# Attention over sixteen images: an earlier copy of the value products' bank, and sixteen passes written out

**Profiler page.** One profiled execution on the slowest core, in us unless ns is written; L12 is line 12 of the kernel. 1 busy time (PEld: TensorE's weight loads), 2 busy tenths in 40 slices (PEclk: granted clock), 3 DMA queues, 4 the chain that ended last, 5 costly groups with the idle time before them and its releaser, 6 DMA issues. The chain is left out here.

```text
span 2689.5 us, 58849 instructions
## 1 busy us (share of the span) xinstructions
PE 2451.9 (91%) x18693; PEld 1304.9 (49%) x18693; DVE 1673.7 (62%) x4869; ACT 1768.1 (66%) x2228; POOL 1419.0 (53%) x1137
## 2 busy tenths in 40 slices
PE   4799999999999999999999974999999999999975
PEld 2334334333433333343343222777777777777754
DVE  5657767766776686687678555555555555555522
ACT  2587777778777777777777752555555555555542
POOL 2434534533543554454355323777777777777750
PEclk9799999999999999999999997999999999999988
DMA  4221112212211211221121344444444444444429
GB/s 98 56 60 38 53 44 59 55 45 58 54 45 50 60 49 43 57 56 52 49 57 51 112 139 157 158 153 174 166 154 162 168 165 157 158 178 157 153 84 334
DMA packets 160582, 276.56 MB, mean 103 GB/s; under 512 B 21828, under 2 KB 129844, under 8 KB 150884
## 3 DMA queue, kind: packets, MB, share of 16 engines
q1 hardware_dynamic: 141908, 245.43, 28.4%
q0 software_dynamic: 13392, 27.97, 2.8%
q10 hardware_dynamic: 5056, 0.42, 0.2%
HBM read 174.07 MB, written 49.69 MB: 83 GB/s over the span
## 5 line engine op out<-in xcount | busy, mean ns | idle before, releaser
L818 ACT ACTIVATE probs<-ps_s 128x1024 f32<-128x1024 f32 x1024 | 1007.9, 1024 | 251.9 <-PE ps_s L717 246.0
L1391 POOL TENSOR_TENSOR h_split<-h_f,h_split 128x512 f16<-128x512 f32 x444 | 551.8, 1243 | 237.7 <-ACT h_f L1368 230.4
L730 PE MATMUL ps_o<-probs,v_aug 128*32 128x512 f32 x4096 | 551.2, 611 | 22.8 <-DVE o_sb L844 21.9
L1364 ACT ACTIVATE h_split<-ps_h,packs 128x512 f16<-128x512 f32 x444 | 305.1, 687 | 391.8 <-PE ps_h L1318 386.0
L1318 PE MATMUL ps_h<-m_xn_t,packs 128*128 128x512 f16 x2220 | 553.7, 380 | 0.5 <-DVE m_xn_t L1453 0.5
L1084 POOL TENSOR_TENSOR inv_norm<-sumsq,minus_half 128x16 f32<-128x16 f32 x128 | 376.2, 2939 | 281.6 <-DVE sumsq L1027 281.1
L1332 PE MATMUL ps_y<-packs,h_split 128*128 128x192 f16 x5328 | 511.9, 245 | 0.6 <-POOL h_split L1391 0.6
L1332 PEld LDWEIGHTS ps_y<-packs,h_split 128*128 128x128 f16 x5328 | 453.1, 97 | 105.1 <-POOL h_split L1391 1.0
L717 PE MATMUL ps_s<-stacks_odd 98*128 98x512 f16 x1024 | 301.5, 386 | 26.8 <-ACT probs L818 13.4
L717 PE MATMUL ps_s<-even 98*128 98x512 f16 x1024 | 300.9, 384 | 13.1 <-ACT probs L818 11.2
L1368 ACT ACTIVATE h_f<-ps_h,packs 128x512 f32<-128x512 f32 x444 | 301.7, 679 | 0.0
(11 more groups left out here) (213 smaller groups left out, 2807.4 us busy)
## 6 DMA issues: line engine op xcount, KB each, us to landing
packs<-expert_pack SPq DMA_DIRECT2D x74, 1635.0 KB, 6.7
even<-heads SPq DMA_DIRECT2D x192, 96.0 KB, 2.3
stacks_odd<-heads SPq DMA_DIRECT2D x192, 96.0 KB, 2.3
tile_rows<-sorted_rows SPq DMA_DIRECT2D x37, 400.0 KB
tokens<-in_x_dram SPq DMA_DIRECT2D x17, 768.0 KB, 5.5
y_in<-y_tokens SPq DMA_DIRECT2D x16, 768.0 KB, 8.6
out_dram<-y_out SPq DMA_DIRECT2D x16, 768.0 KB, 6.7
even<-heads SPq DMA_DIRECT2D x128, 48.0 KB
```

The lines of the kernel that those rows point to most:

```text
L730: mm = pe.matmul(ps_o[32 * j:32 * j + 32, :], v_aug[:, par, m, g * GH + j, :], probs[:, (GH * p + j) % PRING, i * HALF:(i + 1) * HALF], st ...
L818: act.activation(probs[:, u % PRING, :], ps_s[:, u % 2, :, :].rearrange("p f n -> p (f n)"), ACT.Exp).then_inc(s_probs, 1)
L1364: act.activation(h_split[:, n % HSPLIT, 0, :], ps_h[:, n % HBUF, :], ACT.Gelu, bias=bias1(par, slot, k), scale=1.0 / WSCALE)
L1391: pool.tensor_tensor(h_split[:, n % HSPLIT, 1, :], h_f32[:, n % HBUF, :], h_split[:, n % HSPLIT, 0, :], ALU.subtract).then_inc(s_h, 1)
```

**Old kernel.**

- time, median of 3 runs (lowest, highest): 2689.95 us (2688.51, 2692.71)
- the profiled execution: time, span: 2691.2 us, 2689.5 us
- busy TensorE, weight load: 2451.9 us (91%), 1304.9 us (49%)
- busy VectorE, ScalarE, GpSimd: 1673.7 us, 1768.1 us, 1419.0 us
- exponentials `probs<-ps_s` (L818), 1024: 1007.9 us, 1024 ns each
- value products `ps_o<-probs,v_aug` (L730), 4096: 551.2 us busy
- copies `o_sb<-ps_o` (L844), 64: 683 ns each (median)
- instruction queues (q8, q14): 226 packets, 2.74 MB

**Task.**

```python
x = x + _L0_conv_ref(_ln_c(x), ...)            # attention over 1024 tokens, 8 heads of 24, 16 images
t = _to_tokens(x)
t = t + _L0_ffn_ref(_ln_t(t), ...)             # 4 experts, the best 2 of each token
x = _from_tokens(t, x)

# attention
qkv = x_flat @ qkv_w.T + qkv_b
q, k = _l2norm(q), _l2norm(k)
attn = softmax(einsum('bhnd,bhmd->bhnm', q, k) * temperature)
out = einsum('bhnm,bhmd->bhnd', attn, v)
out = out.transpose(0, 2, 1, 3).reshape(B, N, C) @ proj_w.T + proj_b

# experts
masked = probs * mask; masked = masked / (sum(masked) + 1e-09)
h = gelu(einsum('bsd,edh->ebsh', x, w1) + b1)
y = einsum('ebsh,ehd->ebsd', h, w2) + b2
out = einsum('bse,ebsd->bsd', masked, y)
```

**Patch.** VectorE issues the copy of the bank at the beginning of a phase's unit 3 in place of its unit 4 (`TAKE_AT` is read in `dve_image`). Every engine's loop over images 3 to 14 is replaced by the same passes one after the other, with the image number known when the program is written, so that the waits compare with constants. With it goes one load: in the loop image 14 also loaded an image that nobody used (image 0 again), and in image 15 SyncE therefore waits for one load less.

```diff
--- before.py
+++ after.py
@@ -62,7 +62,7 @@
 PHASE = UNITS // 4
 
 PV_UNITS = [GH * p + at for p in range(UNITS // GH) for at in ((6, 7) if p % (PHASE // GH) == 0 else (5, 7))]
-TAKE_AT = 4
+TAKE_AT = 3
 BANKS = 3
 PRING = 8
 QRING = 2
@@ -685,7 +685,7 @@
         if isinstance(img, int) and img == B - 1:
 
             sp.wait_ge(s_job, jobs_before(B - 1))
-            sp.wait_ge(s_x, 16 * (B + 1))
+            sp.wait_ge(s_x, 16 * B)
             sp.wait_ge(s_xn, NT * B)
             sp.wait_ge(s_res, NT // 2 * B)
             for e in range(NE):
@@ -1154,12 +1154,8 @@
         def _(sp):
             sp_image(sp, -1, 1)
             sp_image(sp, 0, 0)
-            sp_image(sp, 1, 1)
-            sp_image(sp, 2, 0)
-            with sp.Fori(0, B // 2 - 2) as i:
-                for k in range(2):
-                    sp_image(sp, i * 2 + 3 + k, 1 - k)
-            sp_image(sp, B - 1, 1)
+            for img in range(1, B):
+                sp_image(sp, img, img % 2)
             sp_image(sp, B, 0)
             sp.wait_ge(mlp.s_pack, 16 * (NE * (NK + 1) + 2 * NE))
 
@@ -1167,36 +1163,24 @@
         def _(pe):
             pe_image(pe, -1, 1, attend=False)
             pe_image(pe, 0, 0)
-            pe_image(pe, 1, 1)
-            pe_image(pe, 2, 0)
-            with pe.Fori(0, B // 2 - 2) as i:
-                for k in range(2):
-                    pe_image(pe, i * 2 + 3 + k, 1 - k)
-            pe_image(pe, B - 1, 1)
+            for img in range(1, B):
+                pe_image(pe, img, img % 2)
             pe_image(pe, B, 0, attend=False)
 
...
```

More of the change, by code:

```diff
@@ L1181, in _ @@
             act_image(act, 0, 0)
[L1182 to L1187, removed]
+            for img in range(1, B):
+                act_image(act, img, img % 2)
             act_image(act, B, 0, attend=False)
@@ L1193, in _ @@
             pool_image(pool, 0, 0)
[L1194 to L1199, removed]
+            for img in range(1, B):
+                pool_image(pool, img, img % 2)
             pool_image(pool, B, 0)
@@ L1207, in _ @@
             dve_image(dve, 0, 0)
[L1208 to L1213, removed]
+            for img in range(1, B):
+                dve_image(dve, img, img % 2)
             dve_image(dve, B, 0, attend=False)
```

**After the run.** New time over old: 0.9851, so faster.

The kernel took 2649.91 us (median of 4 runs, 2648.60 to 2650.99) against 2691.07 us before in the same comparison: a ratio of 0.9851, 95% interval 0.9837 to 0.9865, or 41 us less.

A forecast was written before the change was run, and what follows sets the result against it. The prediction took TensorE to set the attention phase's time, with its waits lengthening it: 2690 - 18 (loop) - 10 (copy) = 2662 us, range 2650 to 2678 us 8 times in 10.

The forecast's parts named there:

- The edges: Attention loop's five iteration ends: 2.3 us TensorE gap plus 1.6 us lost to low clock, 3.9 us each, 19.5 us.
- the loop's term: Attention loop written out: code should flow without gaps, so of the five edges' 19.5 us, 18 us come off.
- The copy: Attention phase starts: o_sb copy up to 1.5 us sooner, cutting TensorE's 18.8 us of waits; 10 us off.
- What was given back: Attention: VectorE's unit 3 evictions 0.7 us later, and TensorE's freed time partly becoming waits for ScalarE's exponentials, already 21.3 us.
- The way to the other side: Attention: written-out code fetched too slowly, twelve TensorE gaps for five, 27 us more, about 2707 us; slower given 0.05.

**Why the time fell by more than was forecast.**

**The main cause.** Most of the gain is the loop's: with the passes written out and the copy left at unit 4 the kernel took 2656.4 us, 32.6 us less than before, and the earlier copy then brought the last 6.5 us. The loop had cost two things. Its five back edges, where an iteration ends and the next begins, made the passes that held one 3.7 us longer (97.23 against 93.51 us, medians), 17.2 us in all. And every looped pass, with an edge or without, was 1.5 us longer than a written-out one (93.51 against 91.99 us), 16.7 us in eleven passes. The two make 33.9 of the 36.1 us by which passes 2 to 13 differ in the two profiled executions (1140.0 and 1103.9 us); 2.0 us more are one pass without an edge in which the granted clock fell.

**The edges were priced rightly.** The forecast read five gaps of 2.3 us and 1.6 us of low clock behind each and counted 3.9 us an edge, of which it booked 18 us. Measured 3.7 us, and 4.0 us with TensorE alone looped (medians of five; one edge of that run cost 7.0 us, with the granted clock low for longer, and the kernel took 2681.2 us, against 2656.4 us with no engine looped). What it did not say is that three engines stand there: TensorE's branch takes 3.45 to 4.03 us, and VectorE and ScalarE begin the next iteration 2.7 to 3.1 us after their own branches. ScalarE's gap lies within TensorE's; VectorE's begins within 0.6 us of the end of TensorE's branch, when TensorE, late itself, does not need VectorE yet. So they cost once. VectorE alone looped costs as much (3.9 us an edge, 2695.3 us) without any branch on TensorE.

**The step that failed was the size of the loop's term.** The forecast said that images 0 to 2 were already straight code, looked there only for gaps, and took the loop to cost its edges alone: 18 us, where 32.6 us were measured. It did not compare the passes' lengths, which the trace of before held: 92.3 us for pass 2, written out for the most part, and 93.5 us for pass 3, looped. The difference is VectorE's: with VectorE alone looped, passes without an edge took 93.59 us, with TensorE alone looped 91.86 us. VectorE's 209 register operations of a looped pass (8.4 us) are the likely reason, since they stand between its evictions; that they and nothing else in VectorE's looped code do it was not tried by itself. Their number is not the measure: with the loop cut to two iterations of six images and the copy moved, the first two passes of an iteration (223 register operations) took 92.5 to 92.7 us, the later ones (214) 91.84 us, 0.2 us more than a written-out pass. Whether it is where they stand, or something else in an iteration's first passes, is open. In TensorE's list this cost bore no name of its own: it was part of its short waits for banks and for the copy, and of its recorded busy time.

**The copy has no size of its own.** The forecast counted 10 us of the 18.8 us that TensorE waited for the copy. Alone, with the loops kept, moving it brought 18.3 us; in the written-out kernel 6.5 us by the medians, and 4.1 us by the profiled passes. The gains do not add: 18.3 + 32.6 = 51 us apart, 41 us together. In part that is because both shorten the same thing, a VectorE that comes late: the moved copy made a looped pass without an edge 0.9 us shorter (93.51 to 92.62 us), a written-out one 0.35 us. In part it is the edges: with the copy alone moved the granted clock fell to the lower of its two levels (1.2 of 2.4 GHz) behind one edge in place of four, and an edge cost 2.4 us in place of 3.7; where the passes are written out there is no edge left to gain at. The forecast added the two changes as if they were separate: with the copy counted last, by the medians, its 10 us were 3.5 us too many, and the loop's 18 us were 14.6 us too few.

**What was given back came from VectorE, not from ScalarE.** The forecast expected TensorE's freed time to turn partly into waits for the exponentials. In twelve written-out passes that wait was 13.3 us with either place of the copy. Instead, with the copy moved ahead, 15.2 us of waits for `o_sb` went and 5.6 us came for an eviction of the query and key products (L862), and the twelve passes became only 4.1 us shorter (1103.9 to 1099.8 us); the list names no more, but TensorE's recorded busy time in them rose by 4.1 us (1053.9 to 1058.0 us) with the same instructions. With the copies on ScalarE instead, VectorE 0.69 us a copy freer, they became 6.7 us shorter again, the busy time fell back to 1053.4 us, and the kernel took 2640.6 us. Nearly all of that gain lies behind one of a pass's four copies, that of its first phase.

**The way to the other side did not come.** Written-out code was fetched fast enough: in passes 2 to 13 TensorE has no wait left that the profile puts down to nothing.

**What stays open:** the 6 us that the loops of ScalarE, GpSimd and SyncE cost together (2656.0 us with only TensorE and VectorE written out). At an edge it is 0.8 us, likely ScalarE's gap of 2.5 to 2.8 us; what makes each pass without an edge 0.3 us longer (91.98 against 91.64 us) was not found. Open too is why the clock fell behind some edges and not behind others, and why in two of the kernels it also fell in passes without an edge.

**What to carry to other kernels.**

Before a loop is written out, compare the length of a looped pass with one that is already straight, not only the gaps at the edges: an engine that is off the critical path can lengthen the passes by what it runs only in the loop (here, most likely, its register operations). An edge is dear where an iteration of one engine is long (914 TensorE records 0.21 us, 2954 records 3.5 us; 94 VectorE records 0.3 us, 370 records 2.8 us or more), and writing out a short loop brought nothing (2652.7 against 2649.9 us). Two changes that make the same engine less late do not add, and a copy that is moved in time on a full engine can still be paid there; here moving it to an engine with room freed it.

**What the runs showed of the hardware.**

- The profile's page does not list register and branch instructions, but the trace records them: on TensorE a backward branch took 0.21 us where the iteration has 914 records and 3.45 to 4.66 us where it has 2954 or 3650. On VectorE and ScalarE the branch record is short, and the next iteration begins 0.2 to 0.3 us after it with some 100 records and 2.7 to 3.3 us after it with 370 to 973 (2.5 to 2.8 us on ScalarE with TensorE and VectorE written out); on GpSimd it began after 0.3 us with 346 and after 2.6 us with 322. The Trainium skill (Advanced Engine Details and Errata, section Control Flow Timing) gives about 108 ns for a compare-and-branch; here branches not taken were below that (0.04 to 0.08 us), taken ones on the other engines too (0.05 to 0.07 us), and the taken ones on TensorE above it.
- Behind a gap of 2 to 3 us on TensorE the granted clock often fell to the lower of its two levels (1.2 of 2.4 GHz); a stretch of 4 us there shows 0.57 to 0.63 of full speed. It fell before the change at four edges of five, with TensorE alone looped at all five, with the copy alone moved at one. With VectorE alone looped, where TensorE had several waits of 0.6 to 1.3 us in a row in place of one gap, it fell at all five too. It also fell where there was no edge: in one pass before the change and in three with VectorE alone looped.
- ScalarE copied the 128x512 bank in 603 ns, VectorE in 691 ns.
